# Another prologue for a sandwich layer: the form of q and k for the maxima first

### Which function is being tuned?

```python
# x: (8, 512, 128)
def attn(x, W_q, W_k, W_v, W_o, W_down_kv, W_up_k, W_up_v):      # H = 16, HD = 8
    q, k, v = x @ W_q, x @ W_k, x @ W_v
    latent_kv = (k + v) @ W_down_kv
    k_rec, v_rec = heads(latent_kv @ W_up_k), heads(latent_kv @ W_up_v)
    scores = jnp.einsum('bhqd,bhkd->bhqk', heads(q), k_rec) / math.sqrt(128)
    scores = scores * jnp.exp(-0.01 * jnp.abs(t[:, None] - t[None, :]))
    out = jnp.einsum('bhqk,bhkd->bhqd', softmax(scores), v_rec)
    return merge(out) @ W_o

def ffn(x, w_gate, w_up, w_down):
    wg, wu, wd = w_gate / 127., w_up / 127., w_down / 127.
    return (silu(x @ wg.T) * (x @ wu.T)) @ wd.T

x = x + layernorm(attn(layernorm(x)))
x = x + layernorm(ffn(layernorm(x)))
```

### What does the change do?

In phase -2 q and k are each split in two rounds: forms QA and KA on their own (first_form and what follows), then QB and KB. SyncE writes QA and KA, and in phase -1 reads groups 0 and 1 of these two forms first, then writes the other two forms and reads them, then group 2, the maxima, group 3 and the x of batch 2. The 15 slots of tiles move from the end of phase -1 to its start (TILES_0 = 0), with a filler matmul behind each slot's pair, and v, the transpose of x, q and k of batch 1 take slots 9 to 12.5, among the tiles. The writes of batch 1 move from the end of phase -1 to phase 0, behind the maxima of group 1. The FFN weights are scaled and turned in phase -2. x of batch 0 is normed ahead of most of the weight folding, its transpose runs before the last fold, the fills of `v_op` come after its norm, and filler matmuls stand at more places of phase -2.

```diff
          (23, "second", 0), (27, "third", 0), (30, "second", 1), (31, "third", 1))
 LEAD = 15
 MAX_TILES = 2
-WARM = {"v": 6, "xT": 3, "q": 3, "k": 0}
+WARM = {"sum": 20, "down": 2, "xT": 4, "up": 2, "q": 2, "k": 4, "split": 64, "tile": 1, "score": 0}
 FILL = {}
 
 
+PRE_0 = ((9, "xT", 0), (11, "q", 0), (12.5, "k", 0))
+NEXT_0 = ((10, "v", 0), (8, "maxT", 4))
+TILES_0 = 0
+
+
 def runs(p):
 
...
@@ -85,6 +90,8 @@
 def jobs(p):
 
     pre, nxt, att, post = runs(p)
+    if p == -1:
+        return sorted(PRE_0 + NEXT_0, key=lambda job: job[0])
     return sorted(((PRE if pre else ()) + (NEXT if nxt else ()) + (ATT if att else ()) + (POST if post else ())),
                   key=lambda job: job[0])
 
...
@@ -117,8 +124,11 @@
 
 def max_tiles(p, n):
 
+    _, nxt, att, _ = runs(p)
+    if p == -1:
+        ahead = n - TILES_0
+        return NG + max(ahead, 0) // GS, range(ahead % GS * MAX_TILES, ahead % GS * MAX_TILES + MAX_TILES) if 0 <= ahead < LEAD else ()
     g, first = (n + LEAD) // GS, (n + LEAD) % GS * MAX_TILES
-    _, nxt, att, _ = runs(p)
     if not (nxt if g >= NG else att):
         return g, ()
     return g, range(first, first + MAX_TILES)
...
@@ -271,6 +284,39 @@
         def side(e, rows):
 
             return slice(HALF * e, HALF * e + rows)
+
+        def spilled_by(j):
+
+            return 16 * (DMAS_OUT * (j + 1) - 3)
+
+        FIRST_FORM = (QA, KA)
+        LATER_FORM = (QB, KB)
+
+        def first_split(eng, ops, step, half, ahead):
+
+            f = (FIRST_FORM if ahead else LATER_FORM)[half]
+            if step == "form":
+                eng.wait_ge(job_read, job_number(-2, "k" if half else "q"))
+                ops.tensor_tensor(forms[:, f, :], qk[:, half, :], grow[:, f % 2, :],
+                                  ALU.mult).then_inc(first_form if ahead else form_ready, 1)
+            elif step == "rest":
+                eng.wait_ge(first_part1 if ahead else part1_ready, half + 1)
+                ops.tensor_tensor(forms[:, f, :], forms[:, f, :], parts[:, 0, f, :],
+                                  ALU.subtract).then_inc(first_rest if ahead else rest1_ready, 1)
+            else:
+                eng.wait_ge(first_part2 if ahead else part2_ready, half + 1)
+                ops.tensor_tensor(parts[:, 2, f, :], forms[:, f, :], parts[:, 1, f, :],
+                                  ALU.subtract).then_inc(first_part3 if ahead else part3_ready, 1)
+
+        def first_cast(act, part, half, ahead):
+
+            f = (FIRST_FORM if ahead else LATER_FORM)[half]
+            if part == 0:
+                act.wait_ge(first_form if ahead else form_ready, half + 1)
+            else:
+                act.wait_ge(first_rest if ahead else rest1_ready, half + 1)
+            done = ((first_part1, first_part2) if ahead else (part1_ready, part2_ready))[part]
+            nc.scalar.copy(parts[:, part, f, :], forms[:, f, :]).then_inc(done, 1)
 
         def split(eng, ops, j, step, half):
 
...
@@ -306,15 +352,38 @@
                         sp.dma_start(op[row:row + HALF + 1:HALF, form, 2 * g:2 * g + 2, :].rearrange("p h (q t) -> p (h q) t", q=T),
                                      neg_max[:, c, :]).then_inc(max_in, 16)
 
-            def parts_out(half, part):
-
-                wait(sp, (part1_ready, part2_ready, part3_ready)[part], 2 * j + half + 1)
+            def row_parts(buf, part, half, form, done):
+
                 of_part = [row for row, q in enumerate((Q_PART, K_PART)[half]) if q == part]
                 step = of_part[1] - of_part[0] if len(of_part) > 1 else 1
+                src = parts[:, part:part + 1, form, :].broadcast_to([P, len(of_part), S])
+                dst = spill[buf, form].rearrange("(n d) (h t) -> (d h) n t", n=len(Q_PART), h=H)
+                sp.dma_start(dst[:, of_part[0]:of_part[-1] + 1:step, :], src).then_inc(done, 16)
+
+            def parts_out(half, part, j=j):
+
+                wait(sp, (part1_ready, part2_ready, part3_ready)[part], 2 * j + half + 1)
                 for form in (2 * half, 2 * half + 1):
-                    src = parts[:, part:part + 1, form, :].broadcast_to([P, len(of_part), S])
-                    dst = spill[par, form].rearrange("(n d) (h t) -> (d h) n t", n=len(Q_PART), h=H)
-                    sp.dma_start(dst[:, of_part[0]:of_part[-1] + 1:step, :], src).then_inc(spilled[half], 16)
+                    row_parts(j % 2, part, half, form, spilled[half])
+
+            def first_out(half, part):
+
+                sp.wait_ge((first_part1, first_part2, first_part3)[part], half + 1)
+                row_parts(0, part, half, FIRST_FORM[half], first_spilled)
+
+            def later_out(half, part):
+
+                sp.wait_ge((part1_ready, part2_ready, part3_ready)[part], half + 1)
+                row_parts(0, part, half, LATER_FORM[half], spilled[half])
+
+            def form_in(g, ahead):
+
+                for half, op in enumerate((q_op[nxt], k_op[nxt])):
+                    f = (FIRST_FORM if ahead else LATER_FORM)[half]
+                    for e in range(2):
+                        first = (PAIRS * e + 2 * g) * S
+                        sp.dma_start(op[side(e, ROWS), f % 2, 2 * g:2 * g + 2, :].rearrange("p h t -> p (h t)"),
+                                     spill[nxt, f, :, first:first + 2 * S]).then_inc(first_in[g] if ahead else operands_in[g], 16)
 
             def group_in(g):
 
@@ -337,31 +406,35 @@
 
             if p == -2:
                 x_load(1)
-                for part in range(3):
-                    parts_out(0, part)
-                    parts_out(1, part)
+                for half, part in ((0, 0), (0, 1), (0, 2), (1, 0), (1, 1), (1, 2)):
+                    first_out(half, part)
                 return
             if p == -1:
+                sp.wait_ge(first_spilled, 16 * DMAS_OUT)
+                form_in(0, True)
+                form_in(1, True)
+                for half, part in ((0, 0), (0, 1), (0, 2), (1, 0), (1, 1), (1, 2)):
+                    later_out(half, part)
                 for half in range(2):
-                    wait(sp, spilled[half], 16 * DMAS_OUT)
-                group_in(0)
-                group_in(1)
+                    sp.wait_ge(spilled[half], spilled_by(0))
+                form_in(0, False)
+                form_in(1, False)
+                group_in(2)
+                maxima_in(4)
+                group_in(3)
                 x_load(2)
-                maxima_in(4)
-                group_in(2)
-                group_in(3)
-                for part in range(3):
-                    parts_out(0, part)
-                    parts_out(1, part)
                 return
             if pre and p > 0:
                 x_load(j)
             if p == 0:
                 maxima_in(1)
+                for half in range(2):
+                    for part in range(3):
+                        parts_out(half, part, 1)
             if load:
                 wait(sp, shifted, SLOTS * p)
                 for half in range(2):
-                    wait(sp, spilled[half], 16 * DMAS_OUT * (p + 2))
+                    sp.wait_ge(spilled[half], spilled_by(p + 1))
                 group_in(0)
             if att and p > 0:
                 maxima_in(1)
...
@@ -422,6 +495,8 @@
             def scores(n):
 
                 g, kt, pair = n // GS, n % GS // 2, n % 2
+                if p == 0 and n % GS == 0 and g < 2:
+                    pe.wait_ge(operands_in[g], 16 * DMAS_IN)
                 if n % GS == 0:
                     pe.wait_ge(max_in, 16 * DMAS_MAX * (p * NG + g + 1))
                 wait(pe, exp_done, SLOTS * p + n - 1)
@@ -460,7 +535,9 @@
                 gg, tiles = max_tiles(p, n)
                 batch, g = (par if gg < NG else nxt), gg % NG
                 for i in tiles[tile:tile + 1]:
-                    if i == 0:
+                    if i == 0 and p + gg // NG == 0 and g < 2:
+                        pe.wait_ge(first_in[g], 16 * DMAS_IN)
+                    elif i == 0:
                         pe.wait_ge(operands_in[g], 16 * DMAS_IN * (p + 1 + gg // NG))
                     wait(pe, rowscore_used, (NG * p + gg) * HG * T + i - 1)
                     h, qt, e = 2 * g + i // GS, i % GS // 2, i % 2
...
@@ -496,6 +573,18 @@
                     wait(pe, job_read, jobs_before(p, n))
                     keep_busy(FILL[n], work[:])
 
+            def keep_warm(n):
+
+                for _ in range(WARM["tile"]):
+                    pe.matmul(score[:, 0, 0, 0:2 * P], filler[:, 0:P], filler[:, 0:2 * P], start=True, stop=True)
+
+            def fold_up():
+
+                pe.wait_ge(fold_copied, 3)
+                for i in range(2):
+                    mm = pe.matmul(score[:, 0, 0, D * i:D * i + D], lat_t[:], wup[:, i, :], start=True, stop=True)
+                mm.then_inc(fold_done, 1)
+
             def turn_weights():
 
                 for m in range(3):
@@ -521,6 +610,9 @@
                 if kind == "xT":
                     pe.wait_ge(normed[0], 2 * (j + 1))
```

(120 more changed lines are left out.)

### What did one profiled run look like?

One profiled execution on the slowest core, in us unless ns is written; L12 is line 12 of the kernel. 1 busy time (PEld: TensorE's weight loads), 2 busy tenths in 40 slices (PEclk: granted clock), 3 DMA queues, 4 the chain that ended last, 5 costly groups with the idle time before them and its releaser, 6 DMA issues.

```text
span 624.5 us, 11756 instructions
## 1 busy us (share of the span) xinstructions
PE 541.4 (87%) x4087; PEld 210.2 (34%) x4088; DVE 502.7 (80%) x1594; ACT 351.6 (56%) x440; POOL 334.6 (54%) x550
## 2 busy tenths in 40 slices
PE   4388997999998999899999999899989898889764
PEld 2122332233333433433243334333433334323322
DVE  2659899779898989898999889898989898974223
ACT  2410566456666675666666675666566655667501
POOL 6164228026964689466936695569743523334442
PEclk9765899679999999999999999999999999999988
DMA  3664873416163344434253606252533400100000
GB/s 89 213 118 93 264 154 119 130 28 139 31 204 86 90 83 143 130 86 103 71 174 88 130 14 210 69 123 49 193 80 82 91 1 3 36 2 20 9 9 17
DMA packets 54268, 58.94 MB, mean 94 GB/s; under 512 B 6593, under 2 KB 41473, under 8 KB 54209
## 3 DMA queue, kind: packets, MB, share of 16 engines
q1 hardware_dynamic: 53648, 56.36, 35.4%
q0 software_dynamic: 560, 1.84, 1.0%
HBM read 30.26 MB, written 27.26 MB: 92 GB/s over the span
## 4 chain that ended last, share of the span: by engine, by line
PE 53%; DVE 29%; POOL 6%; issue 3%; ACT 3%; POOLq 0%; DVEq 0%
DVE max_junk L739 18%; PE o_acc L479 15%; PE rowscore L468 11%; PE work L547 6%; PE work L510 4%; PE work L551 4%; PE score L454 3%; DVE stats L710 3%; DVE score L728 3%; PE score L434 2%; POOL x_res L880 2%; PE work L526 2%; POOL rstd L874 2%; DVE neg_max L761 1%; PE score L439 1%
## 5 line engine op out<-in xcount | busy, mean ns | idle before, releaser
L739 DVE CUSTOM_DVE_ANT_0 max_junk<-rowscore,fix_row 128x512 bf16<-128x512 f32 x512 | 333.5, 682 | 49.2 <-PE rowscore L468 44.6
L628 ACT ACTIVATE probs<-score 128x1024 f32<-128x1024 f32 x256 | 261.8, 1023 | 168.4 <-PE score L454 167.8
L468 PE MATMUL rowscore<-k_op,q_op 48*128 48x512 bf16 x512 | 152.7, 406 | 30.9 <-DVE row_max L739 29.1
L479 PE MATMUL o_acc<-probs,v_op 128*32 128x512 f32 x1024 | 140.1, 620 | 1.1 <-ACT probs L628 1.1
L860 POOL TENSOR_TENSOR spread<-stats 128x4 f32<-128x4 f32 x32 | 6.5, 202 | 214.2 <-DVE stats L710 214.2
L728 DVE TENSOR_TENSOR score<-score,fix_key 128x256 f32<-128x256 f32 x256 | 108.8, 425 | 11.9 <-PE score L443 11.8
L468 PEld LDWEIGHTS rowscore<-k_op,q_op 48*128 48x128 bf16 x512 | 37.3, 93 | 186.7 <-DVE row_max L739 144.2
L454 PE MATMUL score<-q_op,shift_rows 50*128 50x128 bf16 x512 | 59.4, 227 | 0.0
L443 PE MATMUL score<-q_op,k_op 48*128 48x128 bf16 x512 | 58.4, 221 | 0.0
L434 PE MATMUL score<-q_op,k_op 50*128 50x256 bf16 (+2 forms) x384 | 54.5, 277 | 0.4 <-ACT probs L628 0.3
L439 PE MATMUL score<-q_op,k_op 50*128 50x256 bf16 (+2 forms) x384 | 53.4, 274 | 0.0
(11 more groups left out here) (126 smaller groups left out, 626.5 us busy)
## 6 DMA issues: line engine op xcount, KB each, us to landing
qk_rows<-parts SPq DMA_DIRECT2D x32, 384.0 KB, 3.3
q_op<-qk_rows SPq DMA_DIRECT2D x64, 192.0 KB, 3.8
k_op<-qk_rows SPq DMA_DIRECT2D x64, 192.0 KB, 4.8
qk_rows<-parts SPq DMA_DIRECT2D x32, 256.0 KB, 3.6
qk_rows<-parts SPq DMA_DIRECT2D x32, 128.0 KB, 3.0
x_in<-L_attn_x SPq DMA_DIRECT2D x8, 256.0 KB, 2.8
q_op<-neg_max SPq DMA_DIRECT2D x128, 4.0 KB
x_res<-L_attn_x SPq DMA_DIRECT2D x8, 256.0 KB, 4.9
```

The source lines that it names most:

```text
L468: pe.matmul(rowscore[:, e, :], q_op[batch][rows, FORM_A, h, P * qt:P * qt + P], k_op[batch][rows, KEY_A, h, :], start=True, stop=True).the ...
L479: mm = pe.matmul(o_acc[32 * i:32 * i + 32, :], v[:, kt, g * HG + i, :], probs[:, (n + i // 2) % 4, i % 2, :], start=kt == 0, stop=kt == T - 1)
L628: nc.scalar.activation(probs[:, n % 4], score[:, n % 2], ACT.Exp, scale=SCORE_SCALE).then_inc(exp_done, 1)
L739: nc.vector.tensor_tensor_reduce(out=max_junk[:, e, :], in0=rowscore[:, e, :], in1=fix_row[:, first:first + S], scale=1.0, scalar=-3.0e38, ...
```

### How long did it take before?

| what | value |
|---|---|
| time, median of 3 (lowest, highest) | 622.34 us (622.12, 623.22) |
| profiled execution: time, span | 626.28 us, 624.5 us |
| mean granted clock of TensorE | 0.944 |
| PE (TensorE) busy | 541.4 us, 87% |
| DVE (VectorE) busy | 502.7 us, 80% |
| ACT (ScalarE) busy | 351.6 us, 56% |
| POOL (GpSimd) busy | 334.6 us, 54% |
| row maximum (L739 in the profile) | 512 of 682 ns |
| rowscore matmul (L468) | 512 of 406 ns |

### Did it help?

Change in run time: -0.47%.

| what | before | after |
|---|---|---|
| median of 21 runs | 622.89 us | 620.45 us |
| lowest, highest | 620.61, 629.93 us | 615.03, 623.08 us |
| ratio, 95% interval | | 0.9953 (0.9936 to 0.9970) |
| profiled execution: time, span | 626.28, 624.5 us | 615.03, 613.2 us |
| its mean granted clock | 0.944 | 0.965 |

The gain is 2.4 us, 0.5%.

What follows compares the result with a forecast made beforehand. The prediction took the kernel up to batch 0's scores as one chain, which the change shortens. 622.3 - 8 + 1.5, and a little for a higher clock, gave 615.0 us, with 8 in 10 between 608.0 and 621.5.

Steps and rivals of the forecast that it cites:

- First tile at 27 us, 11 earlier: Prologue: shortening what stands ahead of the row-maxima tiles brings the first tile from 38.25 us to near 27.
- The norm of x ahead of the folding: Prologue: norming batch 0's x before the long GpSimd fills and the weight folding saves 4 us before the first tile.
- The smaller casts: Prologue: casts of half the size save about 2 us before the first tile.
- The six writes instead of twelve: SyncE's queue before the first tile: only half of the bytes must be out, saving some 4.5 us.
- one chain of writes and reads: Up to batch 0's scores: q and k forms are made, written, read back, then 30 maxima tiles precede the scores.
- Jobs of batch 1 between the tiles cost 2 to 4 us at the low clock: Among the tiles: batch 1's transpose, v, q and k hold VectorE up for 2 to 4 us.
- Phase 0 starts near 51 instead of 59, 8 us won: End of the prologue: the scores of batch 0 start near 51 us instead of 59, gaining 8 us.
- 1.5 us come back, through third maxima that are late in the queue: Phase 0: batch 1's late writes queue behind the second maxima, so the third maxima may come 1.5 us late.
- A little for a higher clock at phase 0's start: Start of phase 0: a higher granted clock gives a little more gain, with no separate size stated.
- The strongest way to slower: Prologue and phase 0: half clock, 26 us of tiles and an 8 us TensorE stop give 626 us; slower overall 0.09.

### Why was the prediction wrong in its size?

The forecast was 615.0 us, 7.3 faster; the changed kernel took 620.45 against 622.89, 2.4 faster.

**The main cause.** The shorter prologue put phase 0 9.4 and 9.8 us ahead by slot 8 of its 32 (this is called the lead), but slots 8 to 16 gave 3.6 us of that back in one trace of the changed kernel and 6.6 in the other. The row maxima of the third group of heads reached the operands too late: in SyncE's one transfer queue they stood behind the second group's maxima, the twelve writes of batch 1 (3 MB) and eight reads, and TensorE waited 1.04 and 2.83 us for them. The rest of the loss, 2.4 and 2.3 us between slots 8 and 12, goes with GpSimd's late split of batch 1, behind which it normed x late, so that TensorE waited 1.20 and 1.09 us for it. The table tells the two apart. Times are us of one trace each.

| kernel | slots 8 to 12 | slots 12 to 16 | wait for x | wait for the third maxima |
|---|---|---|---|---|
| before, second trace | 7.8 | 7.3 | none | none |
| changed, first trace | 10.2 | 8.5 | 1.20 | 1.04 |
| changed, second trace | 10.1 | 11.6 | 1.09 | 2.83 |
| changed, third maxima ahead of the eight reads | 10.0 | 7.4 | 1.0 | none |
| changed, batch 1 split early | 7.9 | 15.7 | none | 6.96 |
| changed, batch 1 split early and its writes ahead of the second maxima | 7.9 | 7.3 | none | none |

With the third group's four small transfers put ahead of the eight reads the kernel took 617.98 us where the changed kernel took 621.60 on the same chip. On another chip, with batch 1 split earlier and its writes put back ahead of the second maxima, it took 614.78, 8.7 under the 623.52 of the kernel before there; with the earlier split alone 623.82. So the place of the third maxima in the queue is worth 3.6 us, the late split goes with some 2.3 us in slots 8 to 12, and splitting early pays only when the writes go out early too.

**First tile at 27 us, 11 earlier.** A little short, and by errors that cancel: it came at 25.30 instead of 38.25. The norm of x ahead of the folding, put at 4 us, gave 4.2 (its transpose is at 8.70 instead of 12.92). The smaller casts, put at 2, gave 3.4, up to the first write. The six writes instead of twelve, put at 4.5, gave 2.7 up to the first read: they took 5.30 us of queue instead of 9.02, but the first read also waits for the last write to land, and after the last write's issue began that took 3.9 us with six and 2.1 with twelve. Another 2.6 us, from the first read to the first tile (3.9 us instead of 6.5), were not in the sum at all. The prediction also read the prologue as one chain of writes and reads. In the kernel before, the reads for the first tile had landed at 37.99 us, while TensorE was busy with the transpose, q and k of batch 1 until 38.25; so these jobs had to move too before shorter writes and reads could show.

**Jobs of batch 1 between the tiles cost 2 to 4 us at the low clock.** Right: from the first tile to the first score 23.9 us instead of 20.9, at a granted clock of 0.50 up to 44.7 us.

**Phase 0 starts near 51 instead of 59, 8 us won.** Right: the first exponential is 8.0 and 8.4 us earlier in the two traces of the changed kernel than in the second trace of the kernel before (9.6 and 10.0 earlier than in its first), and the lead is 9.4 and 9.8 us at slot 8. With both waits taken away, 7.9 us of lead were left behind slot 16.

**1.5 us come back, through third maxima that are late in the queue.** Here the prediction failed. The mechanism was named, but the term was mis-sized: what came back was 3.6 us in one trace and 6.6 in the other. Of the 6.6, 2.83 were TensorE's wait for the maxima and 1.09 its wait for the x that GpSimd norms, which the prediction left out of the sum. The other 2.7, the remainder, match matmuls at half clock: the k matmul behind the wait took 2.07 us where it takes 1.13 at the full clock, and the clock stood at half from 71.5 to 74.9 and from 85.2 to 88.6. The chain had not been added up from the rows. From the start of the second maxima's issue it took 2.2 us until the first write, 8.1 until the last one, 2.9 until that had landed and 0.5 to the first read, 3.7 for the eight reads, 1.6 until the last of the third maxima was being issued and 5.2 until it had landed: 24.1 us. TensorE came to the scores that need them at 82.2 us, 21.3 us after that issue at 60.88.

**A little for a higher clock at phase 0's start.** Small or nothing: slots 0 to 8 took 15.9 and 16.0 us against 15.8 and 17.3 in the two traces of the kernel before, of which the 17.3 hold a half-clock stretch from 71.8 to 75.2 us.

**The strongest way to slower: tiles stretched to 26 us, the late transfers stopping TensorE for 8 us, 626 us.** The tiles took 23.9 us. The stop did come with the split of batch 1 moved early and the writes left where they were, 6.96 us, and the clock fell as described; the changed kernel itself got away with 1.04 and 2.83 us.

**What stays open.** The two profiled executions of the changed kernel (615.0 and 617.9 us) are below its medians of 620.5 and 621.6, by more than the kernel before's second one (620.8) is below its 622.1. So its typical execution loses some 2 to 4 us more than these traces show, and where is not known. Further time at the half clock is one candidate: 617.9 us went with a mean granted clock of 0.960 and 624.3 with 0.945. But executions with a mean clock of 0.958 to 0.961 still took from 617.9 to 622.3 us, so longer waits are another, and neither was shown. Nor is it shown that the half clock near 72 us follows from the wait for x, since the kernel before has such a stretch at 71.8 to 75.2 us in one trace without that wait. The Trainium skill, page "TensorE: Matmul & The Clock Gate", Part 1, says that the monitor's window runs freely and does not restart with a kernel, so that one kernel meets it differently in each run; the half-clock stretches here, whose places differ between the two traces of either kernel (the first begins at 24.2 and at 23.7 us in those of the changed kernel, and only the second has one at 85.2), agree.

### What carries over to other kernels?

When a stage is moved forward, follow the one queue that all transfers share and add up the chain from one small transfer to the next, writes, landing and reads included: here 24.1 us lay between the issue of one group's maxima and the landing of the next, and TensorE needed the second 21.3 us after the first was issued. A transfer of 4 KB that compute waits for is issued ahead of megabytes that are needed later; moving four of them gave 3.6 us, more than the 2.4 that the whole change had gained. Look for a second wait behind the first: when the split alone was made early, what it saved was lost in a longer wait for the maxima. Take two profiles of each kernel before a difference of half a per cent is explained: here the first pair lay 11.3 us apart and the medians 2.4.

### What did the runs show of the hardware?

The small maxima, 4 KB each, landed 4.56 and 5.16 us after the issue of the last one began, with eight reads of 192 KB in the same queue just ahead of them. Issued ahead of the reads they landed after 1.57 us: 3.6 us sooner, and the kernel as a whole gained 3.6 us by that move. Being small did not let them pass. This agrees with the Trainium skill, page "DMA: Bandwidth & Descriptors", section "Queues, rings and completion order", by which each DMA engine takes a queue's descriptors in ring order.

A wait can cost more than its length. Right behind TensorE's wait of 2.83 us the granted clock was at half for 3.4 us, and from the last 2.5 us of one of 6.96 us on for 6.8 us; the next f32 matmul took 2.07 us instead of 1.13 both times. Behind a wait of 1.04 us the clock stayed full.

Half-clock stretches came and went between executions of the same kernel: the kernel before lost 5.3 us around one of 17.1 us, 114.8 to 131.8, in one trace and did not have it in the other.
